# A transformer forward pass on one core: the experts' weighing shared by three engines, and the attention biases as one row added to all tokens

### What is the reference?

```python
x = x + _L0_attn_a_ref(_layernorm(x, axis=-1), ...)   # attention, 16 heads, rope, causal, biases bq bk bv bp
x = x + _L0_ffn_ref(_layernorm(x, axis=-1), ...)      # 8 linear experts, top 2
x = x + _L0_attn_b_ref(_layernorm(x, axis=-1), ...)   # attention with decay
x = x + _L0_ffn_ref(_layernorm(x, axis=-1), ...)      # the same 8 linear experts
x = x + _L1_attn_a_ref(_layernorm(x, axis=-1), ...)   # grouped attention
x = x + _L1_ffn_ref(_layernorm(x, axis=-1), ...)      # 9 gated experts, top 2
x = x + _L1_attn_b_ref(_layernorm(x, axis=-1), ...)   # attention, bilinear scores, biases wv_b out_b
x = x + _L1_ffn_ref(_layernorm(x, axis=-1), ...)
```

```python
for e in range(E):
    h = xt @ w_in[e].T
    y = y + gates[:, e:e + 1] * (h @ w_out[e].T)
...
vx = x @ wv_w.T + wv_b
...
o = jnp.einsum('bhts,bhsd->bhtd', att, vx)
...
return o @ out_w.T + out_b
```

### What was edited?

The linear expert stage becomes a function of its own. The even experts of a batch go to DVE as before. The odd experts' products are weighed by ACT into SBUF tiles, POOL adds the four tiles with three operations, and DVE adds the sum to x once a batch. The products take four PSUM banks, two for each side. The statistics of a batch are taken among the next batch's experts (after its expert 2), the normalisation after its expert 4, and the turn after its expert 7. The loops over batches are unrolled.

In the attention stages with biases the one-row matmuls are gone. At the stage's start TensorE makes one row bv @ wo + bo, in all 128 partitions, ACT copies it to SBUF, and POOL adds it to all of x in eight operations of 128x512; DVE's first addition to x waits for them. (The attention weights of a token sum to one, so the value bias passes through as a constant.)

```diff
+    bias_spread, bias_full, bias_ready, x_biased = (core.sem(n) for n in ("bias_spread", "bias_full", "bias_ready", "x_biased"))
...
-            vbias, obias = sb("vbias", [1, C]), sb("obias", [1, C])
+
+            vbias, vbias_cols, obias, bias_row = sb("vbias", [P, 1]), sb("vbias_cols", [P, P]), sb("obias", [1, C]), sb("bias_row", [P, C])
...
-            loads += [(vbias[:, :], w["bv"].rearrange("(a c) -> a c", a=1)), (obias[:, :], w["bo"].rearrange("(a c) -> a c", a=1))]
+            loads += [(vbias[:, :], w["bv"].rearrange("(p h) -> p h", h=1)), (obias[:, :], w["bo"].rearrange("(a c) -> a c", a=1))]
...
-                        last = nc.tensor.matmul(out, xcur[:, place, j * P:(j + 1) * P], wv[:, :], start=True, stop=not cfg.bias)
-                        if cfg.bias:
-                            last = nc.tensor.matmul(out, core.ones_row[:, :], vbias[:, :], start=False, stop=True)
+                        last = nc.tensor.matmul(out, xcur[:, place, j * P:(j + 1) * P], wv[:, :], start=True, stop=True)
...
-                                                    stop=(h == cfg.halves - 1 and not cfg.bias))
-                        if cfg.bias:
-                            last = nc.tensor.matmul(out, core.ones_row[:, :], obias[:, :], start=False, stop=True)
+                                                    stop=(h == cfg.halves - 1))
...
+            if cfg.bias:
+                pe.wait_ge(bias_spread, 1)
+                nc.tensor.matmul(out_bank[:, 0, 0:C], vbias_cols[:, :], wo[:, 0, :], start=True, stop=False)
+                nc.tensor.matmul(out_bank[:, 0, 0:C], core.ones_row[:, :], obias[:, :], start=False, stop=True).then_inc(bias_full, 1)
...
                 unit(1, 1, 0, u)
+            if cfg.bias:
+                pe.wait_ge(bias_ready, 1)
             bodies(pe, body)
...
+            if cfg.bias:
+                act.wait_ge(bias_full, 1)
+                nc.scalar.copy(bias_row[:, :], out_bank[:, 0, 0:C]).then_inc(bias_ready, 1)
             bodies(act, body)
...
+            if cfg.bias:
+                pool.wait_ge(bias_ready, 1)
+                for b in range(B):
+                    tokens = core.x[:, b * TB:(b + 1) * TB, :]
+                    nc.gpsimd.tensor_tensor(tokens, tokens, bias_row[:, :].unsqueeze(1).to_broadcast([P, TB, C]), ALU.add).then_inc(x_biased, 1)
...
+                    if cfg.bias:
+                        dve.wait_ge(x_biased, B)
                     nc.vector.tensor_tensor(tokens, spare.rearrange("p (j c) -> p j c", j=TB), tokens, ALU.add)\
...
+            if cfg.bias:
+                nc.vector.tensor_copy(vbias_cols[:, :], vbias[:, 0:1].to_broadcast([P, P])).then_inc(bias_spread, 1)
```

Of the new stage_linear (lines of the old stage_ffn left out):

```diff
+def stage_linear(core, w, experts):
...
+        weighed, sums = sb("weighed", [P, len(ODD), T]), sb("sums", [P, 2, T])
+        down_bank = core.psum(ctx, "down_bank", [P, BANKS, T])
...
+                sp.dma_start(dst, src).then_inc(S["weights_loaded"], 16)
+            for b in range(B):
+                if b >= 2:
+                    sp.wait_ge(S["odd_full"], nth(b - 2, E - 1) + 1)
+                sp.dma_start(xcur[:, b % 2, :], core.xT[:, b * T:(b + 1) * T]).then_inc(xcur_ready[b % 2], 16)
...
+            def rstd(b):
+                pool.wait_ge(S["var_ready"], b + 1)
+                norm_rstd(nc, core).then_inc(S["rstd_ready"], 1)
+
+            for b in range(B):
+                if b > 0:
+                    rstd(b - 1)
+                for i in range(1, len(ODD)):
+                    pool.wait_ge(S["weighed"], b * len(ODD) + i + 1)
+                    if i == 1 and b >= 2:
+                        pool.wait_ge(S["sums_added"], b - 1)
+                    if i > 1:
+                        pool.wait_ge(S["summed"], b * (len(ODD) - 1) + i - 1)
+                    made = nc.gpsimd.tensor_tensor(sums[:, b % 2, :], weighed[:, 0, :] if i == 1 else sums[:, b % 2, :], weighed[:, i, :], ALU.add)
+                    made.then_inc(S["summed"], 1)
+            rstd(B - 1)
...
+            def down(b, e):
+                bank = e % BANKS
+                if nth(b, e) >= 2:
+                    pe.wait_ge(S["weighed"] if e % 2 else S["combined"], nth(b, e) - 1)
                 for j in range(TB):
+                    last = nc.tensor.matmul(down_bank[:, bank, j * C:(j + 1) * C], xcur[:, b % 2, j * P:(j + 1) * P], both[:, e, :],
+                                            start=True, stop=True)
+                last.then_inc(S["odd_full"] if e % 2 else S["even_full"], 1)
...
+            for b in range(B):
+                pe.wait_ge(xcur_ready[b % 2], 16 * (b // 2 + 1))
                 for e in range(E):
+                    down(b, e)
+                if b > 0:
+                    turn(b - 1)
             turn(B - 1)
...
+                act.wait_ge(S["turned"], b + 1)
+                nc.scalar.copy(core.xT[:, b * T:(b + 1) * T], norm_bank[:, :]).then_inc(S["taken"], 1)
+
+            act.wait_ge(S["gates_ready"], 1)
+            for b in range(B):
+                for i, e in enumerate(ODD):
+                    act.wait_ge(S["odd_full"], nth(b, e) + 1)
+                    if b > 0:
+
+                        act.wait_ge(S["summed"], (b - 1) * (len(ODD) - 1) + max(i, 1))
+                    for j in range(TB):
+                        n = b * TB + j
+                        last = nc.scalar.activation(weighed[:, i, j * C:(j + 1) * C], down_bank[:, e % BANKS, j * C:(j + 1) * C], ACT.Copy,
+                                                    scale=gates[:, n, e:e + 1])
+                    last.then_inc(S["weighed"], 1)
+                if b > 0:
                     take(b - 1)
             take(B - 1)
...
+            def combine(b, e):
+                dve.wait_ge(S["even_full"], nth(b, e) + 1)
+                if e > 0:
+                    dve.wait_ge(S["combined"], nth(b, e))
+                for j in range(TB):
+                    n = b * TB + j
+                    last = nc.vector.scalar_tensor_tensor(core.x[:, n, :], down_bank[:, e % BANKS, j * C:(j + 1) * C], gates[:, n, e:e + 1],
+                                                          core.x[:, n, :], ALU.mult, ALU.add)
+                last.then_inc(S["combined"], 1)
+
+            def add_sums(b):
+                dve.wait_ge(S["summed"], (b + 1) * (len(ODD) - 1))
+                dve.wait_ge(S["combined"], nth(b, E - 2) + 1)
+                mine = slice(b * TB, (b + 1) * TB)
+                nc.vector.tensor_tensor(core.x[:, mine, :], sums[:, b % 2, :].rearrange("p (j c) -> p j c", j=TB), core.x[:, mine, :], ALU.add)\
+                  .then_inc(S["sums_added"], 1)
+                dve.wait_ge(S["sums_added"], b + 1)
+                chain.at(b * NORM_STEPS)
+                norm_stats(nc, dve, core, chain, b).then_inc(S["var_ready"], 1)
+
+            def apply(b):
+                dve.wait_ge(S["rstd_ready"], b + 1)
+                if b > 0:
+                    dve.wait_ge(S["turned"], b)
+                norm_apply(nc, core, b).then_inc(S["xn_ready"], 1)
+
+            for b in range(B):
+                for e in range(0, E, 2):
+                    combine(b, e)
+                    if b > 0 and e == 2:
+                        add_sums(b - 1)
+                    if b > 0 and e == 4:
+                        apply(b - 1)
+            add_sums(B - 1)
+            apply(B - 1)
...
-                stage_ffn(core, {n: dram["f_" + n] for n in ("router", "w_in", "w_out")}, 8, None)
+                stage_linear(core, {n: dram["f_" + n] for n in ("router", "w_in", "w_out")}, 8)
```

More of the change, by code:

```diff
@@ L1022, in choose @@
     chain.settle(dve)
-def stage_ffn(core, w, experts, hidden):
+def stage_linear(core, w, experts):
     nc = core.nc
[L1029 to L1039, removed]
+    E, N = experts, B * TB
+    BANKS = 4
+    ODD = range(1, E, 2)
+    assert E % BANKS == 0
+    names = ("router_loaded", "weights_loaded", "xcur_even", "xcur_odd", "order_ready", "logits_full", "diff_ready", "exp_ready", "gates_ready",
+             "mixed_full", "mixed_taken", "even_full", "odd_full", "combined", "weighed", "summed", "sums_ready", "sums_added",
+             "var_ready", "rstd_ready", "xn_ready", "turned", "taken")
+    S = {n: core.sem(n) for n in names}
+    xcur_ready = [S["xcur_even"], S["xcur_odd"]]
     route_chain, chain = Count(core.sem("route_chain")), Count(core.sem("ffn_chain"))
@@ L1044, in sb @@
             return core.sbuf(ctx, name, shape, dtype)
-        N = B * TB
+        F = w["w_in"].shape[1] // P
         router = sb("router", [P, E])
@@ L1053, in stage_ffn, with nth @@
         xcur = sb("xcur", [P, 2, T])
[L1054 to L1067, removed]
+        w_in, w_out, both = sb("w_in", [P, E, F, C]), sb("w_out", [P, E, F, C]), sb("w_both", [P, E, C])
+        weighed, sums = sb("weighed", [P, len(ODD), T]), sb("sums", [P, 2, T])
+        down_bank = core.psum(ctx, "down_bank", [P, BANKS, T])
+        mixed_bank = core.psum(ctx, "mixed_bank", [P, 2, T])
```

(146 more changed lines are left out.)

### What does the profiler show before the change?

The page is one execution under the profiler, slowest core; times in us unless marked ns, Lnnn a source line. Parts: engine busy times, 40 slices in busy tenths (PEclk is TensorE's granted clock), DMA queues, the critical chain, the costliest instruction groups (busy, mean ns, idle before and its releaser), DMA issues. The chain is left out here.

```text
span 4327.5 us, 71615 instructions
## 1 busy us (share of the span) xinstructions
PE 3556.4 (82%) x22503; PEld 2181.1 (50%) x22546; DVE 3005.1 (69%) x5699; ACT 2410.3 (56%) x4606; POOL 1809.5 (42%) x1726
## 2 busy tenths in 40 slices
PE   3888876799999999999998758898869758888596
PEld 1444455466666666666666643333337513232374
DVE  3666646799898999898999565666543457778533
ACT  1433420699999999999998102333324435556343
POOL 2221100677667767667665023333207611010075
PEclk9988978899999999999999778999979869999698
DMA  2222210111111111111110111212111222121113
GB/s 59 48 45 40 39 47 14 40 25 25 27 23 25 25 25 25 23 25 25 25 22 18 52 50 38 57 40 57 30 51 52 76 55 50 33 55 25 51 52 96
DMA packets 142917, 171.59 MB, mean 40 GB/s; under 512 B 21016, under 2 KB 104156, under 8 KB 142560
## 3 DMA queue, kind: packets, MB, share of 16 engines
q1 hardware_dynamic: 131056, 144.09, 14.1%
q0 software_dynamic: 9216, 18.89, 1.6%
q10 hardware_dynamic: 2304, 4.20, 0.3%
HBM read 86.89 MB, written 36.18 MB: 28 GB/s over the span
## 5 line engine op out<-in xcount | busy, mean ns | idle before, releaser
L796 ACT ACTIVATE probs<-score_bank 128x1024 f32<-128x1024 f32 (+1 forms) x576 | 563.6, 979 | 830.2 <-PE score_bank L673 828.6
L935 DVE TENSOR_REDUCE maxima<-max_bank 128x2 f32<-128x1024 f32 (+2 forms) x576 | 667.5, 1161 | 423.2 <-PE max_bank L633 422.3
L2309 POOL TENSOR_TENSOR g<-knorm,e_tab 128x512 f32<-128x512 f32 (+3 forms) x512 | 450.0, 911 | 378.0 <-ACT knorm L2147 372.1
L688 PE MATMUL out_bank<-probs,v 128*32 128x256 f32 (+2 forms) x4352 | 429.3, 410 | 1.0 <-ACT probs L796 0.6
L673 PE MATMUL score_bank<-q,k 64*128 64x512 bf16 (+2 forms) x1504 | 309.3, 373 | 124.6 <-DVE maxima L935 57.9
L1847 PE MATMUL proj_bank<-xT,pack 128*128 128x512 f32 x768 | 388.2, 615 | 22.3 <-issue 12.3
L633 PE MATMUL max_bank<-k,q 62*128 62x512 bf16 (+3 forms) x1525 | 321.2, 379 | 46.9 <-DMA q<-v_scratch 22.9
L1893 PE MATMUL y_bank<-v,pT 128*128 128x128 f32 x2560 | 333.3, 289 | 29.2 <-ACT scaled L2178 29.2
L127 POOL TENSOR_TENSOR rstd<-var_eps,minus_half 128x4 f32<-128x4 f32 x64 | 67.4, 1054 | 677.1 <-DVE var_eps L122 677.0
L1893 PEld LDWEIGHTS y_bank<-v,pT 128*128 128x128 f32 x2560 | 321.8, 206 | 31.8 <-issue 31.8
L1867 PE MATMUL s_bank<-k,q 128*128 128x512 f32 (+3 forms) x1024 | 299.4, 435 | 5.5 <-POOL q L2291 4.0
(11 more groups left out here) (278 smaller groups left out, 8220.4 us busy)
## 6 DMA issues: line engine op xcount, KB each, us to landing
swapped<-crossed SPq DMA_DIRECT2D x256, 128.0 KB, 2.3
q<-g_scratch SPq DMA_DIRECT2D x96, 128.0 KB, 3.1
xcur<-xT SPq DMA_DIRECT2D x40, 256.0 KB, 2.3
y_all<-expert_rows SPq DMA_DIRECT2D x32, 256.0 KB, 5.7
a_scratch<-parts SPq DMA_DIRECT2D x16, 384.0 KB, 2.5
k<-a_scratch SPq DMA_DIRECT2D x96, 64.0 KB
q<-a_scratch SPq DMA_DIRECT2D x96, 64.0 KB
g_scratch<-parts SPq DMA_DIRECT2D x16, 384.0 KB, 2.5
```

What stands on the lines that cost most here:

```text
L688: last = nc.tensor.matmul(out_bank[ST * r:ST * (r + 1), g % OP, low:high], v[:, place, j, cfg.khead(g * HG + r), :], probs[:, where, r % 2 ...
L796: nc.scalar.activation(probs[:, (g * NS + o) % SLOTS, :, 0:width], score_bank[:, o % SP_, :, 0:width], ACT.Exp, scale=cfg.scale).then_inc( ...
L935: nc.vector.tensor_reduce(out, found, AX_X, ALU.max).then_inc(max_free, 1)
L2309: last = nc.gpsimd.tensor_tensor(part(g[:, m % 2], i), knorm[:, 0:WIDTH[i]], part(e_tab[:, parity(m)], i), ALU.mult)
```

### What were the times without the change?

| | us |
|---|---|
| time, median of 3 runs (lowest to highest) | 4309.92 (4307.96 to 4314.76) |
| the profiled execution's own time | 4329.7 |
| its span | 4327.5 |
| PE busy, share of the span | 3556.4, 82% |
| DVE busy | 3005.1, 69% |
| ACT busy | 2410.3, 56% |
| POOL busy | 1809.5, 42% |
| DVE weighs and adds an expert's block (L1224), 512 operations | 339 to 353 ns each |
| POOL adds or subtracts two 128x512 tiles (L849), 56 operations | 1168 ns each |
| first linear stage, first weighing to last normalisation | 629.7 to 748.7 |
| second linear stage, first to last weighing | 2432.3 to 2549.1 |

### What did the forecast say?

DVE was taken to pace the linear stages before, TensorE after; TensorE was the busiest engine in attention. Linear 64 us plus attention 21 minus bias row 2 gave 83 us less: 4227 us, range 4188 to 4268.

### Did it help?

Run time went down by 2.3%.

| | before | after |
|---|---|---|
| time, median (lowest to highest), us | 4308.94 (4300.59 to 4314.76), 4 runs | 4208.17 (4205.0 to 4219.28), 4 runs |
| ratio, 95% interval | | 0.9772 [0.9748, 0.9796] |
| the profiled execution's own time; its span | 4329.7; 4327.5 | 4208.24; 4206.4 |
| DVE busy | 3005.1 | 2977.2 |
| ACT busy | 2410.3 | 2486.9 |

The account below looks back on a forecast made before the run.

Parts of the forecast that it names:

- DVE sets the pace of the linear stage: Linear expert stage before: DVE spends 1.12 us weighing plus 0.21 us per expert, then statistics and normalisation; 14.2 to 15.0 us a batch.
- TensorE then binds, at 10.5 us a batch, 32 us gained a stage: Linear stages after: weight loads 8.2 to 10.7 us a batch plus some waits; 88 in place of 120 us, 64 for two.
- about 3 us: Linear stage after: DVE's norm per batch, its wait filled, within DVE's estimated 9.3 us a batch.
- the way to the other side: TensorE's clock falls, POOL slows DVE's SBUF accesses, linear stages gain nothing; POOL's eight additions stall attention: 4320 us; slower 0.03.
- ACT and POOL don't bind: Linear stage after, per batch: ACT about 5 us, POOL's three additions and root about 4.6 us, so neither sets the pace.
- The clock: Linear stages: TensorE's clock might fall with denser matmuls, part of the 4320 us case; loads take 10.7 us at granted 0.80.
- A one-row pass costs 0.12 to 0.16 us, and 60% of it reaches the time: Attention stages: removing 256 one-row passes saves TensorE 31 to 40 us, of which 21 us reach the time.
- The bias row and POOL's eight additions cost 2 us: Attention stages: bias row costs about 1 us TensorE wait per stage; POOL's 9.4 us falls during stack fetching; minus 2 us.
- the attention term: Attention stages with biases: 21 us gained from removed one-row passes, minus 2 us for the bias row.
- the linear term: Two linear expert stages: 32 us gained in each, 64 us together.

### Why was the prediction right in its total, and wrong in how it is made up?

The forecast was 83 us less, 64 from the linear expert stages and 19 from the attention stages. Measured were 100.8 us less (4308.94 to 4208.17). The main cause stands in two nearly equal parts. The kernel with the new linear stage alone gained 55 us (45 to 65): ACT and POOL take half of the weighing off DVE, and the normalisation no longer stands between two batches. The kernel with the bias row alone gained 54 us (45 to 63): 256 one-row passes are gone from TensorE (a float32 product stands in the trace as two matmul instructions, called passes here), and with them the turns between 128-row and one-row passes.

**DVE sets the pace of the linear stage.** Right for the kernel before. DVE took eight weighings of 1.12 us and 0.21 us each, and then a normalisation with nothing beside it. With half of the weighings at ACT, whose four operations took 1.14 us, and the normalisation among the next batch's experts, DVE's busy time fell from 91.6 to 73.0 us a stage and the stages from 119.0 to 94.5 and from 120.7 to 90.6 us. How much the shared weighing, the late normalisation, the two more PSUM banks and the unrolled loops each gave was not measured.

**TensorE then binds, at 10.5 us a batch, 32 us gained a stage.** The size was somewhat too high (24.5 and 30.1 us were gained; a batch took 10.8 us where the clock was full, 12.4 to 13.6 where it was not), and the reason was not this. TensorE's weight loads, put at 8.2 to 10.7 us a batch, took 7.6; then it stood 3.20 us for the normalised batch. The norm was priced at "about 3 us" with the four normalising operations at 1.11 us, and these four alone took 3.00 us in 14 of 16 batches. In the same kernel with POOL's additions held back until they were done, they took 1.11 us again, a batch 8.9 us, a stage 75.6 us, and the kernel 4175.06 us. So 33 us of possible gain by the medians, 42 by the ratios to before, were lost to POOL's additions beside DVE's normalisation and to the lower clock that came with them. Both work on SBUF, and they start together: the additions run from 640.41 us, the normalisation from 640.48. Of its four operations two took 1.28 us and ended 0.08 us after an addition of POOL's did (641.68 and 643.14 us), and the two between took 0.33 us. The Trainium skill, page "SBUF — State Buffer", section "Who interferes with whom", says that VectorE and GpSimd share a pair of SBUF ports, that a DVE operation like `tensor_scalar` in its two-port mode takes that pair for the whole instruction, and that "the other **fully blocks**". The trace agrees: an operation that met an addition already running ended only behind it. That it is the ports, and not another thing that both use, no run here shows.

The trace of the kernel before had this price already, at the end of the decay stage, where the four normalising operations took 2.06 us beside one addition of POOL's:

```profile
2370.74 1.27 POOL L2318 TENSOR_TENSOR x<-x,scaled 128x512 f32<-128x512 f32 x1
2370.80 2.06 DVE L133 TENSOR_SCALAR xn<-x,mean_var,rstd 128x128 f32<-128x128 f32 x4 [1.13 <-POOL rstd L127]
```

The forecast named POOL slowing DVE, together with a falling clock, only as the way to the other side, where it would take the whole gain of the stages, 64 us; it took 33 to 42.

**ACT and POOL don't bind.** Right: in a batch of 10.8 us ACT was busy for 5.2 us and POOL for 4.9, where 5 and 4.6 were reckoned. What POOL did to DVE did not show in its busy time.

**The clock.** It did not fall with the denser matmuls: from the first weighing to the last normalisation its mean was 0.86 and 0.84 in the two stages before, 0.86 and 0.91 after. In some batches after the change it fell to a mean of 0.72, after TensorE had stood 3 us in each batch, and these batches took 13.6 us. With the wait cut to 1.32 us the clock stayed at 1.00 from 605 to 665 us, and its mean was 0.97 and 0.96. That the wait was the reason is suggested by this pair of traces and was not tested apart from the wait.

**A one-row pass costs 0.12 to 0.16 us, and 60% of it reaches the time: 21 us, less 2 for the bias row.** This is the step that failed, by the size of a term: 54 us were measured for 19. The price was taken from unmixed passes of the linear stage. Between 128-row passes a bias pass takes 0.21 us and makes the product's passes take 0.21 us too, in place of 0.112. A group of four products with their biases took 3.40 us at a granted clock of 1.00, the four products alone 1.16: 2.2 us, about twice what was reckoned (8 passes of 0.12 to 0.16 us), in each of 32 groups. Two kernels that take nothing away show it: with the four bias matmuls moved behind the four products the kernel before went to 4274.27 us from 4313.9, and with the bias matmuls given 128 rows in the old order to 4270.9. So about 40 of the 54 us are the turns, and 14 the passes less what the bias row costs, close to the 19 forecast. At a turn the weight load is seen to wait: between unlike passes the load starts with its pass (170.98 us both), between like passes 0.11 us ahead of it. The Trainium skill, page "TensorEngine Tiling (Array Packing)", section "Key Properties", says that changing the tiling mode drains TensorE. The traces agree with it if a one-row matmul is taken as another mode than a 128-row one; how many rows a matmul may have before it counts as the same was not tried. The share let through was somewhat too low as well: of 32 times 2.24 us, 72 us at full clock (an estimate), some 54 reached the time, about three quarters. That includes what the clock gave: its mean rose from 0.91 to 0.94 in the rope stage and from 0.87 to 0.91 in the bilinear one; no run parts this from the passes.

**The bias row and POOL's eight additions cost 2 us.** No run measures it by itself; the trace shows no stall from it in the rope stage. POOL's busy time in the rope stage grew by 9.8 us (106.6 to 116.4), as reckoned. The additions ran from 72.52 to 82.32 us, and POOL then stood idle until 112.35 us for want of work. ACT's first operation on the stage's scores began at 107.2 us, where it began at 107.6 before.

The total came out within the range because the attention term was too small by 35 us and the linear term too large by about 9, and the range reached some 40 us to either side. That the two errors went opposite ways is luck. (These are the sizes by the kernels with one part each; the whole change gained 18 us more than was forecast.)

### What carries over to other kernels?

Don't put a matmul of one row between matmuls of 128 rows: gather the small ones at the end of the group, or give them all rows, and the passes cost half (float32, 128 columns, as measured here); better still, take a term that is the same for all tokens out of the loop. When work goes to POOL, ask what DVE does at the same moment, and let POOL's SBUF operations wait for those of DVE that stand on the critical path: one wait gave 33 us here. A wait that POOL's own instruction ends starts DVE and POOL at the same moment, so look there first. Price an instruction from rows in which it has the neighbours that it has in your loop.

### What did the runs show of the hardware that was not expected?

- At a granted clock of 1.00, float32 passes of 128x128 start 0.112 us apart in a row (one-row passes too, eight in 1.15 us), and 0.21 us apart where pairs of 128-row and one-row passes alternate.
- Four normalising operations of DVE on 128x128 float32 in SBUF take 1.11 us alone and 3.00 us beside POOL's additions of 128x512 float32 tiles: two of the four take 1.28 us and end 0.08 us behind an addition, the other two take 0.33 us. DVE's weighings, which take one input from PSUM and one from SBUF, took 1.11 to 1.12 us beside them, as alone.
- POOL's first addition beside the normalisation took 1.26 us, as alone (1.27), the two behind it 2.79 us together, where they took 2.70 us with no normalisation beside them; DVE bore nearly the whole delay.
